# Third layer of a four-layer graph network: natural scores one or three a tile, negated bf16 row maxima straight from their pass, their row copied by VectorE, value sum ahead of the stacks

**Profile.** How to read it: one execution, slowest core, us unless ns; L and a number is a source line. 1 busy time by engine, 2 the same in 40 slices (tenths; PEclk the granted TensorE clock), 3 DMA queues, 4 the chain that set the end, 5 groups by cost and what they waited for, 6 DMA issues and landing times.

```text
span 3613.4 us, 52017 instructions
## 1 busy us (share of the span) xinstructions
PE 2548.7 (71%) x16285; PEld 1205.7 (33%) x16357; DVE 2474.8 (68%) x6894; ACT 1729.9 (48%) x1909; POOL 1453.5 (40%) x954
## 2 busy tenths in 40 slices
PE   3667865678757777568686686856967569667685
PEld 1242242422424224242243422333233332424324
DVE  4795657866677766776667675776757767578674
ACT  1453634645446454364543554544644436346362
POOL 1343624345243452334533354333634326243362
PEclk8887978889878888778897798977989779888797
DMA  2001000010000100001000010000100000000100
GB/s 71 7 1 36 1 7 6 1 36 1 7 7 1 36 1 7 6 5 33 1 8 6 9 28 1 7 7 15 22 1 7 7 21 16 1 6 1 28 9 6
DMA packets 47309, 43.12 MB, mean 12 GB/s; under 512 B 14576, under 2 KB 33648, under 8 KB 47024
## 3 DMA queue, kind: packets, MB, share of 16 engines
q1 hardware_dynamic: 47024, 39.57, 4.5%
HBM read 10.03 MB, written 4.19 MB: 4 GB/s over the span
## 4 chain that ended last, share of the span: by engine, by line
issue 41%; POOL 25%; PE 18%; DVE 12%; ACT 4%; POOLq 1%; DVEq 0%; ACTq 0%
POOL maps L477 13%; PE ps L1490 4%; DVE maps L951 2%; PE ps L1225 2%; PE ps L1253 2%; PE ps L1215 2%; PE ps L1206 2%; POOL bufd L439 2%; POOL rstd L409 2%; DVE maps L915 1%; PE ps L1317 1%; POOL arena L464 1%; POOL arena L461 1%; POOL arena L465 1%; PE ps L1267 1%
## 5 line engine op out<-in xcount | busy, mean ns | idle before, releaser
L1044 DVE CUSTOM_DVE_ANT_0 junk<-ps,block_n 128x512 bf16<-128x512 f32 x1024 | 658.4, 685 | 296.0 <-issue 290.7
L477 POOL TENSOR_TENSOR maps<-maps,mask_t 128x1024 f32<-128x1024 f32 x304 | 644.0, 2134 | 415.3 <-ACT maps L615 415.3
L615 ACT ACTIVATE maps<-ps,bias 128x1024 f32<-128x1024 f32 x512 | 560.8, 1113 | 231.0 <-PE ps L1387 149.6
L566 ACT ACTIVATE parts<-maps,sd 128x1024 bf16<-128x1024 f32 x384 | 412.2, 1138 | 210.1 <-DVE maps L915 204.2
L1365 PE MATMUL ps<-arena 96*128 96x512 bf16 x1024 | 412.5, 407 | 58.7 <-DVE msplit L1044 26.2
L1387 PE MATMUL ps<-arena 97*128 97x512 bf16 x1024 | 388.3, 390 | 52.8 <-ACT maps L615 49.1
L951 DVE SCALAR_TENSOR_TENSOR maps<-ps,nlim_t 128x1024 f32<-128x1024 f32 x256 | 301.3, 1219 | 85.8 <-PE ps L1253 84.6
L579 ACT ACTIVATE maps<-maps 128x1024 f32<-128x1024 f32 x256 | 269.9, 1057 | 150.5 <-DVE maps L951 145.8
L1332 PE MATMUL ps<-arena,maps 128*128 128x102 bf16 x4096 | 255.4, 216 | 111.7 <-DVE maps L918 60.8
L915 DVE TENSOR_TENSOR maps<-parts,nlim_t 128x1024 bf16<-128x1024 bf16 x384 | 305.2, 852 | 15.7 <-ACT parts L566 9.1
L1407 PE MATMUL ps<-maps,v 128*32 128x512 f32 x2048 | 275.3, 616 | 0.0
(11 more groups left out here) (242 smaller groups left out, 4330.8 us busy)
## 6 DMA issues: line engine op xcount, KB each, us to landing
arena<-parts SPq DMA_DIRECT2D x768, 32.0 KB, 2.0
maps<-in_adj SPq DMA_DIRECT2D x1, 4096.0 KB, 12.7
xin<-in_x SPq DMA_DIRECT2D x8, 512.0 KB, 4.0
out_x<-xr SPq DMA_DIRECT2D x8, 512.0 KB, 3.2
wqkv<-in_L_gnn_w_qkv SPq DMA_DIRECT2D x1, 192.0 KB, 4.8
ffn<-in_L_gnn_w SPq DMA_DIRECT2D x2, 64.0 KB, 3.5
bufd<-in_L_gnn_a SPq DMA_DIRECT2D x1, 128.0 KB, 4.0
brow<-in_L_gnn_ln_g SPq DMA_DIRECT2D x2, 64.0 KB, 3.7
```

Of the source, the lines that this page charges most:

```text
L477: gated.by(gp.tensor_tensor(tile, tile, mask_t[:, n % NT, :], ALU.mult))
L566: sign_ready.by(act.activation(sign[:, k % 4, :], src, ACT.Sign, bias=sd[:, jt, nh + h:nh + h + 1]))
L615: p2_ready.by(act.activation(maps[:, n % 8, :].rearrange("p (a n) -> p a n", a=2), ps[:, 2 * (n % 2):2 * (n % 2) + 2, :], ACT.Sigmoid, bia ...
L1044: nat_used.by(ve.tensor_tensor_reduce(junk[:, n % 3, :], ps[:, 6 + n % 2, :], block_n[:, it, half * HALF:(half + 1) * HALF], -1.0, 3.0e38, ...
```

**Old kernel.**

| | us |
|---|---|
| median of 3 runs | 3615.97 (3615.76 to 3616.92) |
| the profiled execution's own time | 3615.24 |
| its span | 3613.4 |
| TensorE (PE) busy | 2548.7 (71%) |
| VectorE (DVE) busy | 2474.8 (68%) |
| ScalarE (ACT) busy | 1729.9 (48%) |
| GpSimd (POOL) busy | 1453.5 (40%) |
| DVE L1044, minima of natural scores, x1024 | 658.4 |
| POOL L477, masks, x304 | 644.0 |
| ACT L615, sigmoids, x512 | 560.8 |
| PE L1365, natural scores, x1024 | 412.5 |
| PE L1387, second scores, x1024 | 388.3 |

**Computes.**

```python
qkv = jnp.einsum('fnc,ck->fnk', x, w_qkv)
q, k, v = jnp.split(qkv, 3, axis=-1)        # 8 heads of 16
scores = jnp.einsum('fnhd,fmhd->fhnm', q, k) / jnp.sqrt(D)
scores = jnp.where((adj > 0)[None, None], scores, -1e9)
attn = jax.nn.softmax(scores, axis=-1)
t = jnp.einsum('fhnm,fmhd->fnhd', attn, v).reshape(F, N, C)
x = _layernorm(x + t, ln1_g, ln1_b)
```

**Modification.** Natural scores are taken with all tiles of the first half of the keys and then all of the second; the second pass starts from the first's minimum and writes bf16 `mneg` itself, so the combining operation goes. An even tile sends one natural score and an odd tile three, the third behind the value matmuls; `LEAD` is 8 instead of 6. VectorE copies the row of maxima instead of ScalarE. The value sum stands ahead of the waits for the row of ones and for the stacks.

```diff
--- before.py
+++ after.py
@@ -39,8 +39,14 @@
 
 TERMS2 = [(0, 0), (0, 1), (1, 0), (0, 2), (2, 0), (1, 1)]
 K2 = len(TERMS2) * DH1
-LEAD = 6
+LEAD = 8
 SINK = 40.0
+
+
+def natural_of(n):
+
+    first = 2 * NT + LEAD + 4 * (n // 2)
+    return [k for k in (range(first + 1, first + 4) if n % 2 else range(first, first + 1)) if k < H1 * 2 * NT]
 
 
 def masked_late(n):
@@ -151,7 +157,7 @@
         ew = sb("ew", [P, 4, NT, H1])
         tm = sb("tm", [P, 2, NT, H1])
         rden = sb("rden", [P, NT * H1])
-        msplit = sb("msplit", [P, 2, NT, 2])
+        mhalf = sb("mhalf", [P, 2, NT])
         mneg = sb("mneg", [P, 2, NT], BF16)
         junk = sb("junk", [P, 3, HALF], BF16)
         bias3 = sb("bias3", [P, 3])
@@ -261,7 +267,6 @@
         hn1_ready = signal("hn1_ready", 2)
         nat_ps = signal("nat_ps", H1 * NT * 2)
         nat_used = signal("nat_used", H1 * NT * 2)
-        mneg_ready = signal("mneg_ready", H1)
         mrow_ps = signal("mrow_ps", H1)
         mrow_ready = signal("mrow_ready", H1)
         ones_row = signal("ones_row", 16)
@@ -601,12 +606,6 @@
                 csum2_out.by(act.copy(csum[:, :].rearrange("p (h f) -> p h f", f=F1),
                                       ps[:, 5, 0:H1 * 32].rearrange("p (h f) -> p h f", f=32)[:, :, 0:F1]))
                 for h in range(H1):
-                    def max_row(h):
-                        act.wait_ge(mrow_ps.sem, mrow_ps.at(b, h + 1))
-                        mrow_ready.by(act.copy(stq[K2:K2 + 1, h, :], ps[K2:K2 + 1, 4 + h % 2, :].bitcast(BF16)))
-
-                    if h == 0:
-                        max_row(0)
                     for jt in range(NT):
                         n = h * NT + jt
                         act.wait_ge(s2_ready.sem, s2_ready.at(b, n + 1))
@@ -618,8 +617,6 @@
                         if jt == 4 and h > 0:
                             act.wait_ge(pv2.sem, pv2.at(b, NT // 2 * h))
                             ctx2_out.by(act.copy(ctx2(h - 1), ps[:, 4 + (h - 1) % 2, :]))
-                        if jt == 5 and h + 1 < H1:
-                            max_row(h + 1)
                 act.wait_ge(pv2.sem, pv2.at(b, NT // 2 * H1))
                 ctx2_out.by(act.copy(ctx2(H1 - 1), ps[:, 4 + (H1 - 1) % 2, :]))
                 turn_out(hT, 8 + H1, 4)
@@ -1035,22 +1032,21 @@
                 v_ready.by(ve.tensor_copy(v2[:, :, :, 0:DH1],
                                           ps[:, 4:6, :].rearrange("p a (t h f) -> p (a t) h f", h=H1, f=DH1)))
 
-                def row_max(h, a):
-
-                    it, half = a // 2, a % 2
-                    n = h * 2 * NT + a
-                    ve.wait_ge(nat_ps.sem, nat_ps.at(b, n + 1))
+                def row_max(k):
+
+                    h, half, it = k // (2 * NT), k // NT % 2, k % NT
+                    ve.wait_ge(nat_ps.sem, nat_ps.at(b, k + 1))
                     carry(ve)
+                    half_min = mhalf[:, h % 2, it:it + 1]
                     nat_used.by(ve.tensor_tensor_reduce(
-                        junk[:, n % 3, :], ps[:, 6 + n % 2, :], block_n[:, it, half * HALF:(half + 1) * HALF],
-                        -1.0, 3.0e38, ALU.add, ALU.min, msplit[:, h % 2, it, half:half + 1]))
-
-                def minus_max(h):
-                    ve.wait_ge(nat_used.sem, nat_used.at(b, (h + 1) * 2 * NT))
-                    if h >= 2:
-                        ve.wait_ge(mrow_ps.sem, mrow_ps.at(b, h - 1))
-                    mneg_ready.by(ve.tensor_tensor(mneg[:, h % 2, :], msplit[:, h % 2, :, 0], msplit[:, h % 2, :, 1],
-                                                   ALU.min))
+                        junk[:, k % 3, :], ps[:, 6 + k % 2, :], block_n[:, it, half * HALF:(half + 1) * HALF],
+                        -1.0, half_min if half else 3.0e38, ALU.add, ALU.min,
+                        mneg[:, h % 2, it:it + 1] if half else half_min))
+
+                def row_out(h):
+
+                    ve.wait_ge(mrow_ps.sem, mrow_ps.at(b, h + 1))
+                    mrow_ready.by(ve.tensor_copy(stq[K2:K2 + 1, h, :], ps[K2:K2 + 1, 4 + h % 2, :].bitcast(BF16)))
 
                 def context(q):
 
@@ -1070,19 +1066,19 @@
                                                  lone[:, :, :].rearrange("p t (h f) -> p t h f", f=F1)[:, :, both, :],
                                                  ALU.add))
 
-                for a in range(2 * NT):
-                    row_max(0, a)
-                minus_max(0)
-                for a in range(LEAD):
-                    row_max(1, a)
+                for k in range(2 * NT + 2):
+                    row_max(k)
+                row_out(0)
+                for k in range(2 * NT + 2, 2 * NT + LEAD):
+                    row_max(k)
                 for n in range(H1 * NT):
-                    for k in (2 * NT + LEAD + 2 * n, 2 * NT + LEAD + 2 * n + 1):
-                        if k < H1 * 2 * NT:
-                            row_max(k // (2 * NT), k % (2 * NT))
-                            if k % (2 * NT) == 2 * NT - 1:
-                                minus_max(k // (2 * NT))
-                    if n // NT == H1 - 1 and n % 2 and n % NT < NT - 1:
-                        context(n % NT // 2)
+                    h, jt = n // NT, n % NT
+                    for k in natural_of(n):
+                        row_max(k)
+                    if jt == 6 and h + 1 < H1:
+                        row_out(h + 1)
+                    if h == H1 - 1 and jt % 2 and jt < NT - 1:
+                        context(jt // 2)
 
                 context(H1 // 2 - 1)
                 ve.wait_ge(ctx2_nat.sem, ctx2_nat.at(b, H1 // 2))
@@ -1352,22 +1348,25 @@
                 v_ps.by(rows_of(hT, wqkv[:, 2 * D:3 * D], 4, D, 4))
                 pe.wait_ge(parts_ready.sem, parts_ready.at(b, 2))
                 pe.wait_ge(v_ready.sem, v_ready.at(b, 2))
+                for t in range(NT):
+                    ins = pe.matmul(ps[:, 5, 0:H1 * 32], ones[:, 0:P], v2[:, t, :, :].rearrange("p h f -> p (h f)"),
+                                    start=(t == 0), stop=(t == NT - 1))
+                csum2_ps.by(ins)
                 pe.wait_ge(ones_row.sem, ones_row.at(b, 16))
 
-                def natural_scores(h, a):
-
-                    n = h * 2 * NT + a
-                    it, half = a // 2, a % 2
-                    if a == 0:
+                def natural_scores(k):
+
+                    h, half, it = k // (2 * NT), k // NT % 2, k % NT
+                    if k % (2 * NT) == 0:
                         pe.wait_ge(stack[h].sem, stack[h].at(b, 32 * len(TERMS2)))
-                    if n >= 2:
-                        pe.wait_ge(nat_used.sem, nat_used.at(b, n - 1))
-                    nat_ps.by(pe.matmul(ps[:, 6 + n % 2, :], stq[0:K2, h, it * P:(it + 1) * P],
+                    if k >= 2:
+                        pe.wait_ge(nat_used.sem, nat_used.at(b, k - 1))
+                    nat_ps.by(pe.matmul(ps[:, 6 + k % 2, :], stq[0:K2, h, it * P:(it + 1) * P],
                                         stk[0:K2, h, half * HALF:(half + 1) * HALF], start=True, stop=True))
 
                 def max_row(h):
 
-                    pe.wait_ge(mneg_ready.sem, mneg_ready.at(b, h + 1))
+                    pe.wait_ge(nat_used.sem, nat_used.at(b, (h + 1) * 2 * NT))
                     if h >= 2:
                         pe.wait_ge(ctx2_out.sem, ctx2_out.at(b, h - 1))
                     row = ps[K2:K2 + 1, 4 + h % 2, :].bitcast(BF16)
@@ -1423,31 +1422,27 @@
                                                ctx2(2 * q + e)[:, k * P:(k + 1) * P], ident[:, :])
                         turned.by(ins)
 
-                def natural_next(k):
-                    if k < H1 * 2 * NT:
-                        natural_scores(k // (2 * NT), k % (2 * NT))
-
-                for t in range(NT):
-                    ins = pe.matmul(ps[:, 5, 0:H1 * 32], ones[:, 0:P], v2[:, t, :, :].rearrange("p h f -> p (h f)"),
-                                    start=(t == 0), stop=(t == NT - 1))
-                csum2_ps.by(ins)
                 for k in range(2 * NT + 2):
-                    natural_next(k)
+                    natural_scores(k)
                 max_row(0)
                 for k in range(2 * NT + 2, 2 * NT + 4):
-                    natural_next(k)
+                    natural_scores(k)
                 scores2(0, 0)
                 scores2(0, 1)
                 for k in range(2 * NT + 4, 2 * NT + LEAD):
-                    natural_next(k)
+                    natural_scores(k)
                 for n in range(H1 * NT):
                     h, jt = n // NT, n % NT
+                    ahead = natural_of(n)
                     for half in range(2):
-                        natural_next(2 * NT + LEAD + 2 * n + half)
+                        if len(ahead) > half:
+                            natural_scores(ahead[half])
                         if n + 1 < H1 * NT:
                             scores2(n + 1, half)
                     if jt % 2 and n >= 5:
```

(2 more changed lines are left out.)

**Estimate beforehand.** It took TensorE's wait for the DMA of ones and, inside heads, a TensorE-VectorE loop over two score banks as the bounds. 3616 - 36 (start) + 25 (changes of head) - 4 (combination) = 3601 us, range 3573 to 3636.

**Effect.** Run time went down by 1.1%.

The changed kernel takes 3573.3 us (median of 4 runs, 3570.29 to 3576.41) against 3615.86 us: ratio 0.9887, interval 0.9875 to 0.9899. That is 42.6 us less, where 15 were forecast.

The account below looks back on a forecast made before the run.

Parts of the forecast that it names:

- The value sum ahead of the DMA wait: Start of the third layer: the sum runs nearly all under the DMA of ones, 4.5 us less in 8 batches, -36 us.
- The changes of head: New head's scores start 3.2 us after the value block's end, against 2.75: +0.45 us x 7 heads x 8 batches, +25 us.
- Inside a head I expect nothing: Loop of TensorE and VectorE inside a head: the value block moves within it, but it keeps its length, 3.6 us.
- gives back perhaps 4 us: VectorE in the third layer: without the combination of minima it gives back perhaps 4 us in all.
- The strongest way to the slower side: Changes of head: the row copy waits for a GpSimd operation, 1 us more at each of 56, giving about 3650 us.
- a row copied at twice the rate: Changes of head: if the bf16 row is copied at twice the rate, the boundary costs nothing; about 3576 us.

**Why the prediction was right about the start and wrong about the size.**

The direction and the start were right; the whole came out at almost three times the forecast gain (42.6 us against 15), at the edge of the range. In the traces 39.3 of the 41.5 us lie in the attention stage of the third layer, counted in each batch from the end of the values' copy to the first reciprocal behind the last head (151.3 us before, 146.9 after in the second batch). A stretch at half speed below is one in which TensorE's granted clock was 1.2 instead of 2.4 GHz.

**The value sum ahead of the DMA wait: right, and the main cause.** Forecast was 4.5 us a batch; the first minimum now comes 6.80 us after the values' copy instead of 10.58, 3.8 us a batch or 30 in all. The sum starts 4.8 us sooner, but takes 6.40 us instead of 5.42, and the clock accounts for that: 0.57 of full speed was granted over it, where it was 0.68 (2.4 GHz x 0.57 x 6.40 us and 2.4 GHz x 0.68 x 5.42 us are the same number of cycles to about 1%). Done alone in the kernel before, the earlier sum took the time from 3614.7 to 3589.7 us. That is 25 of some 43 us, and some 33 at a like clock, as the last point shows.

**The changes of head: this step failed.** The prediction had the new head's scores start 0.45 us later at each of seven changes, +25 us, and took all seven as alike. Two things in it were wrong. First, the row copy on VectorE was priced like the fp32 copy of 1024 elements, 1.22 us; it takes 0.70 (696 to 698 ns in all 64). At an inner change the scores start 2.8 us behind the end of the value block, where 3.2 were forecast and 2.7 stood before, and value blocks lie 5.04 us apart against 4.94, +0.10 us. Second, at the last change no natural scores are left to fill TensorE's wait. There ScalarE's row copy, and the sigmoid of tile 6 behind it, were fully on the path: value blocks 5.53 us apart before, 3.35 after. From the row copy of head 6 to the end of the stage the change saves 4.6 us a batch: 1.6 by the clock and 2.4 by the engine of the row copy, measured twice. Moved to VectorE in the kernel before with the sum ahead, it takes this part from 35.5 to 33.0 us; put back on ScalarE in the changed kernel, it takes it from 32.4 to 34.9. The other 0.6 us are, for the most part, the combination's, below. With the row copy alone put back the kernel takes 3635.5 us, 62 us above the change and above even the kernel before; LEAD put back to 6 leaves the time at 3574.3 us, so the tail is not the lead's. Of that run's loss some 35 us are this cause (0.3 us ahead of the first tile, 0.32 us in each of five heads and 2.4 us from head 6 to the end, in 8 batches); 14 us lie outside the stage, and the rest goes with a longer stretch at half speed.

**"Inside a head I expect nothing": a small miss.** Three value blocks behind a change of head came 3.60, 3.34 and 3.59 us apart before, 3.62, 3.47 and 3.66 now, because the second half's minimum reads its start from memory and takes 746 ns instead of 686; with that start made a constant they are back at 3.60, 3.34 and 3.60. A head, from one row copy to the next, is 0.30 us longer (15.48 to 15.78), 0.2 of which goes with the constant start (15.57).

**The combination "gives back perhaps 4 us": about right for the old order, far too little for the new one.** In the old order it holds the last change of head: the transposes start 1.4 us behind the value block's start with it and 0.9 without, and the value blocks lie 3.85 and 3.35 us apart once VectorE copies the row. That is 0.5 us a batch, 4 in all; no run takes it out of the old order alone, so a cost elsewhere is open. In the new order, put back, it takes the kernel from 3573 to 3694 us: it waits for GpSimd's mask (2.0 us instead of 0.17), and the next minimum and TensorE behind it; a head takes 2.0 us more, and more still where further stretches at half speed come with it. The kernel before with only the value sum ahead and the row on VectorE, the combination and the old order kept, took 3580.0 us, and in batches with the same clock its stage is no longer than the changed kernel's (145.2 to 145.9 us against 146.9). So order, starts from memory, LEAD and the dropped combination together bring nothing, and dropping the combination is what makes the new order harmless.

**The strongest way to the slower side was wrong:** VectorE's row copy doesn't wait for GpSimd. At the last change it runs in the middle of a mask and takes the same 0.70 us. The two VectorE operations differ in their operands: the combination reads two tensors in SBUF, the row copy one in PSUM; no run varies the operands alone. The Trainium skill has both, and the trace agrees: "Advanced Engine Details and Errata", GPSIMD Details, says that GpSimd conflicts with VectorE operations in a two-port mode or with two SBUF inputs (2.0 us against 0.17 here); "VectorE: DVE Perf Modes", Why PSUM operands drop a tier, says that a PSUM operand still allows twice the rate through one port where the data are 16 bits wide (0.70 us against 1.22 here).

**The prediction also named a faster case: a row copied at twice the rate, 3576 us. It is nearest to the 3573.3 measured.** Its mechanism, the price of the copy, is what the traces show. The nearness of its sum is in part luck: it knows neither the gain at the last change nor the clock, and has the start 6 us too large.

**What the prediction did not look at: TensorE's clock.** In the kernel before, a half-speed stretch of 10.2 us lies ahead of the steady tiles (17.1 us in one batch), and in 7 of 8 batches one of 3.4 us behind the last change of head. With the value sum alone the first lasts 17.1 us in all 8 batches, at some 2.5 us each, and the second goes in 6 of the 7, at 1.6 us each (row 7 to the end, 21.81 to 20.23 us). The whole change has the first at 10.2 us in every batch and loses the second. Against the value sum alone it has 8 long stretches and a short one fewer, 8 x 2.5 + 1.6 = 22 us, and ends 14 us earlier over the eight stages (1174.4 us against 1188.3): at a like clock its other parts cost about 8 us instead of gaining. The forecast for these parts was +25 - 4 = +21 us, so that term is 13 us off. Against the kernel before the whole change has one long stretch and seven short ones fewer, 2.5 + 7 x 1.6 = 14 us, which make most of the rest of the miss. By this account what the change gains beyond the value sum's 25 us is clock. It is an account and no experiment: what decides how long the stretch lasts was not isolated; the runs show only that it switches with small shifts of the work.

**What to carry to other kernels.**

Price each change of head or block by its own rows, the last one above all: where no independent work is left to fill a wait, a copy whose move to another engine shifted an inner change of head by 0.3 us, up in one order and down in the other, was worth 2.4 us. Before moving a small operation to another engine, look for the same engine's rows with the same kind of operands: here a copy from PSUM ran at 1.22 us in fp32 and 0.70 in bf16, and an operation with two inputs in SBUF waited for a neighbour where the copy did not. And count how long the granted clock stays low in each batch before adding up single parts; here that was worth 14 of 43 us.

**What the runs showed of the hardware.**

- A VectorE `tensor_tensor` of 128 x 8 elements with both inputs in SBUF took 166 ns with GpSimd idle and up to 2023 ns beside GpSimd's masks of 2.1 us: every one of those that met a mask ended within 0.03 us of a mask's end, in the kernel before as in the one with the combination put back.
- VectorE's copy of 1 x 1024 bf16 from PSUM took 696 ns, with or without GpSimd beside it; ScalarE's took 1004; VectorE's copy of 128 x 1024 fp32 from PSUM 1.22 us.
- The fused add and minimum over 512 elements took 746 ns with a start read from memory and 686 with a constant, and one followed another at 0.68 us instead of 0.62. Beside GpSimd's masks its time stayed the same (683 to 693 ns in 512).

```profile
L1041 DVE CUSTOM_DVE_ANT_0 junk<-ps,block_n x512: 683/686/693, 306.0 to 3470.6; 128x512 bf16<-128x512 f32 x171
...
L1041 DVE CUSTOM_DVE_ANT_0 junk<-ps,block_n,mhalf x512: 744/746/752, 311.0 to 3477.7; 128x512 bf16<-128x512 f32 x171
```

- The 16 matmuls of the value sum took 5.42 us at a granted clock of 0.68 and 6.40 us at 0.57.
- The same stage of the same program ran with a half-speed stretch of 10.2 us in some batches and of 17.1 us in others (144.7 and 147.3 us with constant starts; 145.9 and 148.7 with the sum ahead and the row on VectorE).
